# One decoder layer on one core: 32-row score products, scores two units ahead, y summed by DMA, maxima in two instructions

**Trace summary.** The page is one execution under the profiler, slowest core; times in us unless marked ns, Lnnn a source line. Parts: engine busy times, 40 slices in busy tenths (PEclk is TensorE's granted clock), DMA queues, the critical chain, the costliest instruction groups (busy, mean ns, idle before and its releaser), DMA issues.

```text
span 486.8 us, 7703 instructions
## 1 busy us (share of the span) xinstructions
PE 405.3 (83%) x2604; PEld 318.1 (65%) x2636; DVE 373.2 (77%) x485; ACT 271.2 (56%) x779; POOL 237.5 (49%) x266
## 2 busy tenths in 40 slices
PE   3759887888584999997899999989998982689996
PEld 1543766666373787875687787778887862357774
DVE  2783357789989789989888898896888998655431
ACT  1415597476474567763766676775565755052321
POOL 1880244256655476775548477564845834201000
PEclk9977799889897999999899999999999986779999
DMA  9536324453261325314131431422143120000000
GB/s 224 95 76 138 77 47 128 133 167 108 46 172 51 109 57 177 115 39 129 46 108 39 137 110 44 139 81 64 41 133 110 26 84 1 1 0 23 22 23 22
DMA packets 50599, 40.64 MB, mean 83 GB/s; under 512 B 32280, under 2 KB 42720, under 8 KB 50560
## 3 DMA queue, kind: packets, MB, share of 16 engines
q1 hardware_dynamic: 39328, 33.43, 24.2%
q0 software_dynamic: 5120, 5.25, 4.8%
q10 hardware_dynamic: 6112, 1.47, 1.4%
HBM read 26.36 MB, written 1.18 MB: 57 GB/s over the span
## 4 chain that ended last, share of the span: by engine, by line
PE 41%; DVE 19%; issue 13%; POOL 11%; ACT 7%; DMA 5%; SPq 3%; DVEq 0%; ACTq 0%; POOLq 0%
PE ps_p L1035 7%; PE ps_s L1048 6%; PE ps_p L1148 5%; PE ps_p L1250 5%; PE ps_s L1235 4%; POOL rc L422 4%; DVE state L800 4%; PE ps_r L1102 4%; DVE nmax L718 4%; DVE state L793 3%; POOL y L428 3%; PE ps_o L1130 3%; ACT prob L499 3%; DMA kt<-kt 2%; SPq L265 2%
## 5 line engine op out<-in xcount | busy, mean ns | idle before, releaser
L499 ACT ACTIVATE prob<-ps_s,nmax 128x256 f32<-128x256 f32 (+1 forms) x256 | 104.9, 446 | 48.4 <-DVE nmax L718 48.4
L428 POOL TENSOR_TENSOR y<-y,state 128x1024 f32<-128x1024 f32 x32 | 80.3, 2508 | 83.4 <-DVE state L806 83.3
L422 POOL TENSOR_TENSOR rc<-rc,rs 128x512 f32<-128x512 f32 x40 | 56.9, 1422 | 77.0 <-DVE rs L706 49.1
L800 DVE TENSOR_TENSOR_SCAN state<-decay,state 128x1024 f32<-128x1024 f32 x32 | 79.4, 2483 | 2.3 <-ACT decay L525 1.2
L505 ACT ACTIVATE pt<-ps_r 128x512 f32<-128x512 f32 x96 | 53.8, 593 | 46.0 <-PE ps_r L1102 42.3
L1035 PE MATMUL ps_p<-xt_all,wq 128*128 128x256 f32 x256 | 70.2, 421 | 9.2 <-DVE rs L710 6.4
L718 DVE TENSOR_REDUCE nmax<-ps_s 128x2 f32<-128x512 f32 (+1 forms) x96 | 60.3, 683 | 18.2 <-PE ps_s L1059 18.2
L265 POOL DMA_DIRECT2D qt<-rc x128 | 63.6, 502 | 12.0 <-POOL rc L422 9.1
L1148 PE MATMUL ps_p<-wo,attn_t 128*128 128x256 f32 x256 | 63.4, 397 | 7.2 <-DVE x L823 4.1
L1035 PEld LDWEIGHTS ps_p<-xt_all,wq 128*128 128x128 f32 x256 | 50.5, 208 | 23.3 <-DVE rs L710 8.3
L1102 PE MATMUL ps_r<-ident,prob 128*128 128x128 f32 x384 | 54.0, 278 | 12.8 <-ACT pt L505 11.2
(11 more groups left out here) (111 smaller groups left out, 539.1 us busy)
## 6 DMA issues: line engine op xcount, KB each, us to landing
bc<-bc_scratch SPq DMA_DIRECT2D x32, 512.0 KB, 4.7
qt<-rc SPq DMA_DIRECT2D x128, 32.0 KB, 2.0
qt<-rc POOLq DMA_DIRECT2D x128, 32.0 KB, 1.7
kt<-kt SPq DMA_DIRECT2D x8, 256.0 KB, 3.0
wo<-wo_t SPq DMA_DIRECT2D x1, 2048.0 KB, 9.0
wq<-wqkv_t SPq DMA_DIRECT2D x24, 64.0 KB, 2.5
xs<-x SPq DMA_DIRECT2D x1, 1024.0 KB, 7.8
kt<-rc SPq DMA_DIRECT2D x32, 32.0 KB, 2.0
```

What stands on the lines that cost most here:

```text
L422: nc.gpsimd.tensor_tensor(rc[:, r % 2, :, :], rc[:, r % 2, :, :], rs[:], ALU.add).then_inc(rope_add, 1)
L428: nc.gpsimd.tensor_tensor(y[:, v % 2, :], y[:, v % 2, :], state[:, v % 2, :], ALU.add).then_inc(state_free, 1)
L499: nc.scalar.activation(o, i, ACT.Exp, bias=nmax[:, r, c:c + 1], accum_out=rsum[:, r, GRP + head:GRP + head + 1]).then_inc(exp_done, 1)
L800: nc.vector.tensor_tensor_scan(state[:, v % 2, :], decay[:, v % 2, :], state[:, v % 2, :], 0.0, ALU.mult, ALU.add).then_inc(decay_free, 1)
```

**Timings so far.**

| what | before |
|---|---|
| time, median (range) | 487.46 us (486.65 to 488.21) |
| span of the profiled execution | 486.8 us |
| busy PE / DVE / ACT / POOL | 405.3 / 373.2 / 271.2 / 237.5 us |
| scan, L800 on DVE | 32 x 2483 ns mean; 2.29 us for the one at 253.19 us, with POOL idle |
| adding into y, L428 on POOL | 32 x 2508 ns mean |
| widening of reciprocals, L512 on ACT | 32 x 632 ns mean |
| maxima, L718 on DVE | 96 x 683 ns mean |
| query moves, L265 on the SP queue, at 250.50 us | 4 issues, 2.42 us |
| scores of unit 0 start | 34.88 us |
| dt products (four), on the chain at 43.92 us | 4.29 us |
| transposes of unit 0 start, last unit's work ends | 51.92 us, about 412 us |

**Computes.**

```python
# attention of _layernorm(x): 32 query heads in 8 groups of 4
q, k = apply_rope(q), apply_rope(k)            # x*cos + rotate_half(x)*sin, head size 64
logits = einsum('bhqd,bhkd->bhqk', q, k) / sqrt(64), masked causally
x = x + (softmax(logits) @ v) @ Wo.T
# state-space block on ctx_1024 (4 x 256 x 128), 256 channels, 16 states
u = silu(causal_conv(in_proj(ctx)))
dt, B, C = x_proj(u); delta = softplus(dt_proj(dt) + bias); A = -exp(A_log)
state = state * exp(delta * A) + (delta * u) * B       # along the 256 positions
y = sum_n state_n * C_n + D * u
x = x + swapaxes(y * silu(_layernorm(x)))
# feed-forward
x = x + down(silu(gate(_layernorm(x))) * up(_layernorm(x)))
```

**Patch.** The queries and keys stay in the layout that the rotation leaves: `rq` holds 32 rows of each of the four heads, and a score product contracts 32 rows, twice for each head (two halves), in four groups of rows; each key head is copied by DMA to four groups of 32 partitions of a ring of six slots. The key of unit 0 comes straight from a product with weights that ScalarE has repeated four times. Scores are made two units ahead, a head per bank of `ps_s` (four banks instead of three, `ps_o` gone: the value product goes to `ps_r`). The rotation is one VectorE instruction over 1024 elements instead of two over 512. The maxima of a unit are two instructions over all four heads (256 and 128 keys) instead of three. The reciprocals are replicated by products with a broadcast column in place of a widened copy and transposes. GpSimd's add into `y` becomes a DMA that accumulates. The output projection trails by two units in every batch, x is loaded, normalised and transposed by batch, the dt products sit in unit 0, and the scans are spread as `[0]*3 + [1]*26 + [2]*3` instead of `[0]*4 + [1,2,1,2] + [1]*21 + [2,2,1]`.

The core of the diff (buffers, semaphores, the loads and the head are left out where they only follow):

```diff
 NPAR = DC + 3 + NS
 
+SCANS = [0] * 3 + [1] * 26 + [2] * 3
+
+
+def mid_fill(u):
+
+
+    if u == -2:
+        return ("v", 0)
+    if u >= 0 and u % KG == 0 and u // KG + 1 < GROUPS:
+        return ("k", u // KG + 1)
+    if u >= 0 and u % KG == 2 and u // KG + 1 < GROUPS:
+        return ("v", u // KG + 1)
+    if u % KVH == 3 and u // KVH + 1 < B:
+        return ("x", u // KVH + 1)
...
+            def move_k(j, i):
+
+                n = KG * j + i
+                sp.wait_ge(rope_add, ROPE_AT["k", j] + 1)
+                if n >= RING:
+                    sp.wait_ge(score_done, GRP * (n - RING + 1))
+                for h in range(GRP):
+                    sp.dma_start(kt[h * HALF:(h + 1) * HALF, n % RING, :, :], rk[i * HALF:(i + 1) * HALF, :, :]
+                                 ).then_inc(k_in[i], 16)
...
             def add_rope(f):
 
-                r = ROPE_AT[f]
-                pool.wait_ge(rope_mul, 2 * (r + 1))
-                nc.gpsimd.tensor_tensor(rc[:, r % 2, :, :], rc[:, r % 2, :, :], rs[:], ALU.add).then_inc(rope_add, 1)
+                r, (kind, i) = ROPE_AT[f], f
+                pool.wait_ge(rope_mul, r + 1)
+                if kind == "q":
+                    o = rq[:, i % 2, :, :]
+                    if i >= 2:
+                        pool.wait_ge(score_done, GRP * (i - 1))
+                elif kind == "k0":
+                    o = kt[:, 0, :, :]
+                else:
+                    o = rk[:]
+                    if i:
+                        for n in range(KG):
+                            pool.wait_ge(k_in[n], 16 * GRP * (i if n else i - 1))
+                nc.gpsimd.tensor_tensor(o, tmp[:, r % 2, 0, :].rearrange("p (c s) -> p c s", c=2),
+                                        tmp[:, r % 2, 1, :].rearrange("p (c s) -> p c s", c=2)[:, ::-1, :], ALU.add
+                                        ).then_inc(rope_add, 1)
 
             def add_y(v):
 
                 pool.wait_ge(hc_done, v + 1)
-                pool.wait_ge(state_free, v + 1)
-                nc.gpsimd.tensor_tensor(y[:, v % 2, :], y[:, v % 2, :], state[:, v % 2, :], ALU.add
-                                        ).then_inc(state_free, 1)
-
+                if v >= 2:
+                    pool.wait_ge(y_in[v % 2], 16 * (v // 2))
+                nc.gpsimd.dma_start(y[:, v % 2, :], state[:, v % 2, :], accum_op=ALU.add).then_inc(y_in[v % 2], 16)
...
+            def exps(u, heads):
+
                 r = u % 2
-                for k in range(GRP if part == 0 else 2):
-                    if part == 0:
-                        o, i, c = prob0[:, r, k, :], ps_s[:, 0, k * P:(k + 1) * P], k
-                        head = k - GRP
-                    else:
-                        c = GRP + 2 * (part - 1) + k
-                        head = 2 * k + part - 1
-                        o, i = prob1[:, r, c - GRP, :], ps_s[:, part, k * S:(k + 1) * S]
-                    nc.scalar.activation(o, i, ACT.Exp, bias=nmax[:, r, c:c + 1],
-                                         accum_out=rsum[:, r, GRP + head:GRP + head + 1]).then_inc(exp_done, 1)
-
...
-            def widen(u):
-
-                act.wait_ge(rinv_done, u + 1)
-                if u >= 1:
-                    act.wait_ge(rep_done, u)
-                nc.scalar.activation(rwide[:], rinv[:, u % 2, :].rearrange("p (c k) -> p c k", k=1).to_broadcast(
-                    [P, 2 * GRP, HD]), ACT.Copy).then_inc(wide_done, 1)
...
+            act.wait_ge(wk_in[0], 16 * 2 * KT)
+            for k in range(KT):
+                nc.scalar.activation(wk0[:, k, :, :].rearrange("p c (r i) -> p c r i", i=HALF),
+                                     wk[:, k, 0, :, 0:HALF].rearrange("p c (r i) -> p c r i", r=1).to_broadcast(
+                                         [P, 2, GRP, HALF]), ACT.Copy).then_inc(wk0_done, 1)
...
+            def unit(u):
+
+                if u >= 0:
+                    copy_pt(u, 0)
+                for v in scans(u)[:1]:
+                    decays(v)
+                if u >= 0:
+                    copy_pt(u, 1)
+                    copy_pt(u, 2)
+                if u + 2 < UNITS:
+                    exps(u + 2, (0, 1))
+                f = mid_fill(u)
+                if f and f[0] == "v":
+                    copy_v(f[1])
+                if f and f[0] == "x":
+                    copy_x(f[1])
+                if u >= 0:
+                    copy_rep(u)
+                if u + 2 < UNITS:
+                    exps(u + 2, (2, 3))
...
             def rope(f):
 
-                r, ps = ROPE_AT[f], ps_p[:, fill_bank(f), :].rearrange("p (c s) -> p c s", c=2)
+                r = ROPE_AT[f]
+                src = ps_p[:, fill_bank(f), :].rearrange("p (o n) -> p o n", o=1).to_broadcast([P, 2, 2 * S])
+                table = tab[:].rearrange("p o c s -> p o (c s)")
                 dve.wait_ge(proj_done, FILL_AT[f] + 1)
...
                 if f[0] == "q":
-                    nc.vector.tensor_tensor(rc[:, r % 2, :, :], ps, cos_s[:], ALU.mult).then_inc(rope_mul, 1)
-                    nc.vector.tensor_tensor(rs[:], ps[:, ::-1, :], sin_s[:], ALU.mult).then_inc(rope_mul, 1)
+                    nc.vector.tensor_tensor(tmp[:, r % 2, :, :], src, table, ALU.mult).then_inc(rope_mul, 1)
                 else:
-                    nc.vector.scalar_tensor_tensor(rc[:, r % 2, :, :], ps, HD ** 0.5, cos_s[:], ALU.mult, ALU.mult
+                    nc.vector.scalar_tensor_tensor(tmp[:, r % 2, :, :], src, HD ** 0.5, table, ALU.mult, ALU.mult
                                                    ).then_inc(rope_mul, 1)
-                    nc.vector.scalar_tensor_tensor(rs[:], ps[:, ::-1, :], HD ** 0.5, sin_s[:], ALU.mult, ALU.mult
...
             def negmax(u):
 
-                for part in (2, 1, 0):
-                    dve.wait_ge(score_done, u * 3 + 3 - part)
-                    k, c = (GRP, 0) if part == 0 else (2, GRP + 2 * (part - 1))
-                    nc.vector.tensor_reduce(nmax[:, u % 2, c:c + k],
-                                            ps_s[:, part, :].rearrange("p (k s) -> p k s", k=k),
+                r = u % 2
+                dve.wait_ge(score_done, u * GRP + GRP)
+                for t in (1, 0):
+                    a, z = (0, S) if t else (S, S + P)
+                    nc.vector.tensor_reduce(nmax[:, r, t, :], ps_s[:, :, a:z],
                                             AX.X, ALU.max, negate=True).then_inc(nmax_done, 1)
...
             def drive(v):
 
                 n = v // 2
                 dve.wait_ge(bc_in[n % 2], (n // 2 + 1) * 32)
-                dve.wait_ge(state_free, v + 1)
+                dve.wait_ge(ssm_ready, 1 + 2 * (v % 2 + 1))
+                if v >= 2:
+                    dve.wait_ge(y_in[v % 2], 16 * (v // 2))
...
             def unit(u):
 
                 todo = scans(u)
+                if u + 3 < UNITS:
+                    rope(("q", u + 3))
+                if -1 <= u < UNITS - 1:
+                    reciprocals(u + 1)
+                if u >= KVH + 2 and u % KVH == 2:
+                    add_attention(u // KVH - 1)
                 if u + 2 < UNITS:
...
-                    add_attention(u // KVH - 2)
-                if u == UNITS - KVH // 2:
-                    add_attention(LAST - 1)
+                    negmax(u + 2)
+                if u == 0:
+                    dt_bias(0, 0)
+                    dt_bias(0, 1)
+                if u == 3:
+                    softplus_second(1)
                 for v in todo[:1]:
                     drive(v)
+                if u >= 0 and u % KG == 0 and u // KG + 1 < GROUPS:
+                    rope(("k", u // KG + 1))
+                for v in todo[:1]:
                     scan(v)
-                if u % KG == 1 and u // KG + 1 < GROUPS:
-                    rope(("k", u // KG + 1))
-                if u + 1 < UNITS:
-                    reciprocals(u + 1)
+                if u == 0:
+                    dt_bias(1, 0)
+                if u >= 0:
+                    scale_attn(u)
+                if u == 0:
+                    dt_bias(1, 1)
                 for v in todo[:1]:
                     times_c(v)
                 for v in todo[1:]:
                     drive(v)
                     scan(v)
...
             def scores(u):
 
-                r, j = u % 2, u // KG
-                pe.wait_ge(q_sp[r], 16 * q_moves * (u // 2 + 1))
-                pe.wait_ge(q_pool[r], 16 * q_moves * (u // 2 + 1))
-                pe.wait_ge(k_in[j % 2], 16 * (j // 2 + 1))
-
...
-                def dot(bank, col, h, t, keys, start=False):
-
-                    lo = (h % 2) * HD
-                    return nc.tensor.matmul(ps_s[:, bank, col:col + keys],
-                                            qt[lo:lo + HD, r, h // 2, t * P:(t + 1) * P],
-                                            kt[lo:lo + HD, j % 2, u % KG, 0:keys], start=start, stop=False)
-
-                def mask(bank):
-
-                    if bank == 0:
```

(184 more changed lines are left out.)

719 lines of the change are left out of this document (330 added, 389 removed).

**Effect.** Change in run time: -2.8%.

The changed kernel takes 473.27 us (median of 4 runs, 472.27 to 474.57) against 487.05 us for the kernel before beside it: ratio 0.972, 95% interval 0.9692 to 0.9748, or 13.8 us less. The profiled execution spans 472.5 us.

A forecast was written before the change was run, and what follows sets the result against it. It took late units as bound by TensorE, early ones partly by chains. Terms +35 - 25 - 15 + 3 + 4 gave +2 us, or -17 with full overlap; taking near -10, it predicted 477 us, range 456 to 500.

The forecast's parts named there:

- the sum: Forecast's total over the whole kernel: +35 - 25 - 15 + 3 + 4 = +2 us with scores at 2.2 us.
- GpSimd's add into y goes off the path: In the units: the add (2.51 us mean) leaves the path, with VectorE scan time, 2.48 us against 2.29 with GpSimd idle.
- Scores two units ahead save 25 us of idle time: Between 42 and 394 us: TensorE's idle 40 us should shrink to about 15, -25 us.
- TensorE's work rises by 35 us: In the attention units: scores 0.6 and replication 0.5, about +1.1 us a unit, 35 us in all.
- The replication: In each unit: reciprocals by eight products instead of four transposes, 1.1 us instead of 0.60.
- The scores: In each unit: sixteen products of 32 rows take 2.2 us, between 1.6 with full overlap and 3.2 without.
- The head (all ahead of the first unit) saves 15 us: Kernel start: quarter of x loaded, key ready, key doubling (2.88 us) dropped, dt products (4.29 us) moved: -15 us.
- The accumulating DMA adds 3 us at the end: Kernel end: the last landing of the DMA that sums y adds some 3 us.
- The maxima are worth nothing: In each unit: two instructions for maxima in place of three save at most 0.2 us, off the bottleneck.
- +35 - 25 + 4: Units: TensorE work +35 us, idle time saved by scores two units ahead -25, waits left in the first units +4.
- -10: Whole kernel: the change in us taken as likeliest, between the sums for scores at 2.2 and 1.6 us.
- the +2 and the -17: Whole kernel: summed change in us with scores at 2.2 us, and with row groups overlapping fully (1.6 us).

**Why the prediction was right in its number and wrong in its reasons.**

The forecast was 477 us (456 to 500), faster with a chance of 0.64; measured were 473.27 us, 13.8 us or 2.8% less than before. The direction held and the size was near, but the sum that led there was put together from the wrong terms.

**The main cause** is two parts of the change that the sum gave nothing or next to nothing: y summed by DMA instead of by GpSimd, and the output projection made two units later in every batch instead of a batch later, with two per unit at the end. Put alone into the kernel before, the DMA brought 486.84 to 475.81 us and the even projection brought it to 477.72 us; both together brought 489.0 to 469.43 us, a ratio of 0.962, where the whole change has 0.972. In the changed kernel, with GpSimd's add put back for the DMA and nothing else, 7.7 us were lost (480.93 us). The rest of the redesign, taken together, costs some 5 us.

- *GpSimd's add into y goes off the path.* This step failed. The add was counted as off the path, with 0.19 us for the scan, read as a mean. It held VectorE up: a scan that met an add took 4.34 us instead of 2.29; the mean drive (the product of du and B ahead of each scan) took 1553 ns instead of 1215, and with the add back in the changed kernel 2418 ns. This lay on the path: with the DMA alone put into the kernel before, the two long intervals behind the units with two scans went from 16.2 and 17.8 us to 12.5 and 14.7, and with the add back in the changed kernel VectorE was busy 99.37 of the 100 us from 200 to 300 us. The mean of 32 scans hid the few that cost 2 us each. How much of the 11.0 us came instead from GpSimd's own order of work, out of which the DMA takes 80.3 us of adds, is not shown.
- *The order of the output projections.* It was missing from the sum. Before, a late unit carried two projections, 3.7 us of TensorE, and the first of them took 12.3 us, with the second projection gone 8.9; batch 0 carried none, and TensorE idled 8.5 of the 48 us from 42 to 90 us. Spreading them, with the additions into x that follow, removed 9.1 us by itself, since the moved work fills idle time in batch 0: with it there, unit 8 came at 145.4 us, no later than 146.1.
- *Scores two units ahead save 25 us of idle time.* The idle time did go: between 90 and 300 us from 27.5 to 2.2 us. The second unit of lead was not the cause. With scores one unit ahead the changed kernel took 470.45 us, no longer than with two, and TensorE idled the same 2.2 us. The DMA and the even projection alone, in the kernel before, took the idle time to 14.9 us; what removed the other 12.7 us in the changed kernel was not singled out, and that stretch also has the dearer replications in it.
- *TensorE's work rises by 35 us.* Too much. The replication was right (1.1 forecast, 1.09 us measured, 0.49 us more per unit, 16 us in all). The scores were forecast at 2.2 us, 0.6 more than before; they took 1.59, nothing more: 0.6 us a unit or 19 us too much, since four groups of 32 rows overlapped twice as far as two of 64. In all TensorE was busy only 7.5 us longer. The same products also took less time where TensorE idled less: with the DMA alone put into the kernel before, the same work kept TensorE busy 397.0 instead of 405.3 us, at a granted clock of 0.94 instead of 0.92 from 90 to 200 us and 1.00 instead of 0.98 from 200 to 300 us.
- *The head (all ahead of the first unit) saves 15 us.* It saved next to nothing. The first scores did come at 20.7 us instead of 34.9, but the replication of unit 0 came only 1.3 us earlier, and that of unit 4 was 6.8 us later (106.0 against 99.2). The SP queue issues the key copies at about 0.6 us each ahead of query weights; TensorE waited 3.9 us for such weights before 35.3 us and again before 70.9 us.
- *The accumulating DMA adds 3 us at the end.* The 3 us were taken without a row; the last landing cost about 2.4: 4.9 us from the last product with C to the gate, against 2.5 with GpSimd. Not foreseen was that two more waits of VectorE for these DMAs, 0.8 and 3.9 us, fall into the last units, which have two scans each. From the replication of unit 31 to the end the changed kernel takes 7.0 us more than the kernel before.
- *The maxima are worth nothing.* Right. Four instructions over pairs of heads took 1.95 us a unit instead of 1.82, and the kernel 472.94 us, the same within its interval.

That 477 lay so near 473.27 is luck: errors cancelled. By stretch, the sum had -15 us for the head, +14 for the units (+35 - 25 + 4; -5 with the scores at 1.6 us) and +3 for the end, and -10 was taken between the +2 and the -17 that these make. The two profiled executions show -1.3 us up to the replication of unit 0, -20.0 from there to that of unit 31, and +7.0 behind it. The head was about 14 us too kind and the end 4, and the units came out 15 to 34 us better than the sum had them, where the two parts that it hardly counted are worth 19.6 us together. How the 5 us that the rest of the redesign costs divide between its parts, among them the new spread of the scans over the units, was not tried one by one.

**What to carry to other kernels.**

When VectorE and GpSimd both work from SBUF, look at the longest instance of a group beside its mean, and at what GpSimd does in that moment: one collision nearly doubled a scan here (4.34 us instead of 2.29), and a DMA that accumulates took the add off both engines. Look for TensorE work that can be moved from full stretches into those where TensorE waits; here this alone gave 9.1 us. A longer lead of one stage over the next pays only while TensorE still waits for that stage; here one unit was enough, and the second brought nothing. When several changes go in together, try the main ones alone in the kernel before: here two of them were worth more than all.

**What the runs showed that had not been expected.**

- 32 records of 32-row products in f32 took 1.59 us, 16 of 64-row products 1.58: halving the rows of a group cost TensorE nothing with four groups in turn.
- The drive took 2418 ns on average with GpSimd's add in the changed kernel (1215 without): the add ahead of it was still running when it started (from 249.16 to 251.51 us, the drive from 250.18 to 252.60 us); the maxima, whose input is in PSUM, kept their length (0.67 us beside such an add, 0.68 without).
- The accumulating DMA of 512 KB landed after 5.4 us in the median; in the stretch with two scans per unit one shows 8.75 us on the chain of waits, and VectorE waited 3.9 us for it.
